# A fused four-layer block: where layer A's small work runs, how the first filling is paced, and another order

**Profiler page.** One profiled execution on the slowest core, in us unless ns is written; L12 is line 12 of the kernel. 1 busy time (PEld: TensorE's weight loads), 2 busy tenths in 40 slices (PEclk: granted clock), 3 DMA queues, 4 the chain that ended last, 5 costly groups with the idle time before them and its releaser, 6 DMA issues.

```text
span 131.4 us, 3323 instructions; the slowest of 8 cores (130.8 to 131.4 us)
## 1 busy us (share of the span) xinstructions
PE 120.5 (92%) x1126; PEld 90.0 (68%) x1126; DVE 105.2 (80%) x357; ACT 86.5 (66%) x200; POOL 45.1 (34%) x72
## 2 busy tenths in 40 slices
PE   6997979999999999999999699797899999999991
PEld 2344634665589999999964356343546899999990
DVE  3489999864589997899899993897837999979941
ACT  4014599979828954787616799813999595659750
POOL 1362696990500130255020243347133681500000
PEclk9999999999999999999999999999999999999999
DMA  3769910000000000000000000000000000001001
GB/s 105 162 192 247 276 68 5 0 0 5 0 0 7 0 0 2 0 5 0 0 0 5 0 2 0 5 0 0 0 5 5 0 5 0 0 0 44 3 0 40
DMA packets 1968, 3.91 MB, mean 30 GB/s; under 512 B 160, under 2 KB 1184, under 8 KB 1952
## 3 DMA queue, kind: packets, MB, share of 16 engines
q1 hardware_dynamic: 1664, 3.09, 8.4%
q10 hardware_dynamic: 288, 0.61, 2.1%
HBM read 3.44 MB, written 0.26 MB: 28 GB/s over the span
## 4 chain that ended last, share of the span: by engine, by line
PE 70%; DVE 10%; ACT 9%; issue 6%; POOL 2%; DVEq 0%; POOLq 0%; ACTq 0%
PE psum L678 11%; PE psum L512 9%; PE psum L606 8%; PE psum L658 7%; PE psum L660 6%; PE psum L659 6%; PE psum L668 6%; DVE qs L992 5%; ACT probs L752 5%; PE psum L593 3%; PE psum L537 3%; PE psum L543 2%; PE psum L617 2%; PE psum L636 2%; PE psum L573 2%
## 5 line engine op out<-in xcount | busy, mean ns | idle before, releaser
L752 ACT ACTIVATE probs<-psum 128x1024 f32<-128x1024 f32 x32 | 31.0, 1036 | 4.3 <-PE psum L593 4.2
L773 ACT ACTIVATE probs<-psum,half_gates 128x128 f32<-128x128 f32 x72 | 22.0, 369 | 10.8 <-PE psum L660 8.2
L512 PE MATMUL psum<-warm 128*128 128x512 bf16 x62 | 20.1, 431 | 4.0 <-DVE warm L895 1.2
L658 PE MATMUL psum<-w_hi,x_hi 128*128 128x256 f32 x72 | 22.5, 313 | 0.0
L1171 DVE SCALAR_TENSOR_TENSOR probs<-probs,half_squares,psum 128x128 f32<-128x128 f32 x72 | 21.0, 340 | 0.4
L992 DVE TENSOR_REDUCE qs<-psum 128x4 fp32r<-128x1024 f32 x16 | 19.0, 1220 | 1.9 <-PE psum L573 1.8
L678 PE MATMUL psum<-w,probs 128*128 128x128 f32 x144 | 20.2, 277 | 0.0
L815 POOL TENSOR_TENSOR rstd<-vare,minus_half 128x2 f32<-128x2 f32 x8 | 5.7, 718 | 42.1 <-DVE vare L924 42.1
L660 PE MATMUL psum<-w_hi,x_lo 128*128 128x256 f32 x72 | 20.1, 280 | 0.0
L659 PE MATMUL psum<-w_lo,x_hi 128*128 128x256 f32 x72 | 20.1, 279 | 0.0
L678 PEld LDWEIGHTS psum<-w,probs 128*128 128x128 f32 x144 | 18.0, 191 | 0.1
(11 more groups left out here) (119 smaller groups left out, 204.7 us busy)
## 6 DMA issues: line engine op xcount, KB each, us to landing
w<-in_w SPq DMA_DIRECT2D x3, 576.0 KB, 6.4
late<-in_late SPq DMA_DIRECT2D x1, 776.0 KB, 8.9
small<-in_small ACTq DMA_DIRECT2D x1, 344.0 KB, 5.6
front<-in_front ACTq DMA_DIRECT2D x1, 256.0 KB, 3.4
x<-in_x SPq DMA_DIRECT2D x2, 128.0 KB, 4.5
out<-x SPq DMA_DIRECT2D x2, 128.0 KB, 2.3
```

What stands on the lines that cost most here:

```text
L512: pe.matmul(banks(step)[:, 0:512], warm[:, 0:P], warm[:], start=True, stop=True)
L658: pe.matmul(to_c, x_hi_c, hi, start=True, stop=False)
L752: act.activation(probs[s][:, 2 * (g % 4):2 * (g % 4) + 2, :, :].rearrange("p j c s -> p (j c s)"), banks(("scores", layer, s, g // 2), g % ...
L773: ins = act.activation(to[:, c, :], of[:, c, :], ACT.Tanh, scale=half_gates[s][:, c, e:e + 1])
```

**Old kernel.**

- time, median of 3 (lowest, highest): 133.5 us (133.37, 133.69)
- the profiled execution's own time; its span: 133.17 us; 131.4 us
- busy share of the span: PE, DVE, ACT, POOL: 92%, 80%, 66%, 34%
- of PE's busy time, filling matmuls (62): 20.1 us
- PE busy in 0 to 10, 34 to 64, 64 to 96 us: 8.57, 30.0, 27.6 us
- DVE busy in 64 to 96 us: 27.18 us of 32
- x of sequence 0 lands; of sequence 1 lands: before 4.33 us; before 6.75 us
- GpSimd zeroes v and key slots of s 0; key slots alone: 6.22 to 8.74 us; 7.79 to 8.74 us

**Reference program.**

```python
x = x + attn_a(layernorm(x), Wqkv, bqkv, Wproj, bproj, qn_w, kn_w)
x = x + ffn(layernorm(x), gate_w, w1, w2, w3, w1s, w2s, w3s)
x = x + attn_b(layernorm(x), Wq, Wk, Wv, Wo, lambdas)
x = x + ffn(layernorm(x), gate_w, w1, w2, w3, w1s, w2s, w3s)

# attn_a, 16 heads of 8: q and k go through rms_norm, q * qn_w, k * kn_w
out = softmax(q @ k.T / sqrt(8)) @ v;  return out @ Wproj.T + bproj
# ffn: one shared expert and the 2 best of 8 routed ones
scores = softmax(xt @ gate_w.T);  top_scores, sel = top_k(scores, 2)
h = silu(xe @ w1[e]) * (xe @ w3[e]);  out += h @ w2[e]   # xe = xt * top_score
# attn_b, 8 heads of two halves: rotary q and k, softmax each half,
# probs[0] - lam * probs[1], then @ v, a norm of each head, @ Wo.T
```

**Change tried.**

- q's scaling in layer A goes from VectorE to GpSimd, and the copies of layer A's transposed keys from ScalarE to VectorE.
- The start has 8 filling matmuls, not 9; then one after x has landed, and one after each of x's first two statistics signals, where three ran on x's landing. IDLE has 59 matmuls with the start in all, not 62; two, not four, ahead of the first transposes.
- The zeroing of slots stands first in GpSimd's and VectorE's lists, but for sequence 1's keys, which stay near 15 us.
- The router's logits are no longer scaled into SBUF: maxima, indices and differences read PSUM, and the exponential takes 1/std as its scale, in two instructions.
- PLAN, ROOM and IDLE are new for all layers. In layer A the second key half of each sequence is turned later; in H the last four experts of sequence 0 come later among those of sequence 1.

```diff
-        "fill_q": ((0.60,), (17.28,)),
+        "fill_q": ((0.60,), (1.46,)),
-        "fill_k": ((8.44,), (14.71,)),
+        "fill_k": ((1.77,), (14.96,)),
-        "fill_v": ((6.87,), (15.60,)),
+        "fill_v": ((2.66,), (0.21,)),
...
-        "k_turn": ((13.51, 14.10), (22.20, 22.58)),
-        "kt_keep": ((14.29, 15.15), (24.17, 24.65)),
+        "k_turn": ((13.34, 17.56), (18.55, 27.37)),
+        "kt_keep_a": ((13.96, 18.18), (19.13, 27.95)),
...
-WARM_START, WARM_NORM = 9, 3
+WARM_START = 8
...
-    ("x_turn", "A", 0, 0): 4, ("project", "A", 0, 0): 1, ("x_turn", "A", 1, 0): 2, ("project", "A", 1, 0): 4,
+    ("x_turn", "A", 0, 0): 2, ("project", "A", 0, 0): 3, ("x_turn", "A", 1, 0): 1, ("project", "A", 1, 0): 6,
...
+            if name == "logits":
+                return shift_sb.upto(layer, s), idx_sb.upto(layer, s)
...
                 pe.wait_ge(x_loaded[0], 16)
-                keep_warm(first, WARM_NORM)
+                keep_warm(first, 1)
+                for n in range(2):
+                    pe.wait_ge(*mv_sb.upto("A", 0, n + 1))
+                    keep_warm(first, 1)
...
                     act.wait_ge(*shift_sb.upto(layer, s))
-                    act.activation(power[s][:], shifted[s][:], ACT.Exp).then_inc(pow_sb.of(s), 1)
+                    act.wait_ge(*rstd_sb.upto(layer, s, 1))
+                    for c in range(CHUNKS):
+                        ins = act.activation(power[s][:, c, :], shifted[s][:, c, :], ACT.Exp, scale=rstd[s][:, c:c + 1])
+                    ins.then_inc(pow_sb.of(s), 1)
...
+                def q_scale(layer, s, i):
+
+                    pool.wait_ge(scales_ready, 1)
+                    pool.wait_ge(*qkv_sb.upto(layer, s))
+                    pool.tensor_tensor(qk[s][:, 0, :].rearrange("p (c d) -> p c d", c=CHUNKS), qkv[s][:, 0, :, :],
+                                      qk_scale[:].unsqueeze(1).broadcast_to([P, CHUNKS, DIM]), ALU.mult).then_inc(q_scaled.of(s), 1)
...
+                def kt_keep_a(layer, s, p):
+                    dve.wait_ge(*kt_mm.upto(layer, s, p + 1))
+                    dve.tensor_copy(half(kt[s], p), banks(("k_turn", layer, s, p))).then_inc(kt_sb.of(s), 1)
...
-                def lg_keep(layer, s, i):
-                    dve.wait_ge(*lg_mm.upto(layer, s))
-                    of = banks(("logits", layer, s, 0))[:, 0:CHUNKS * E].rearrange("p (c e) -> p c e", e=E)
-                    dve.wait_ge(*rstd_sb.upto(layer, s, 1))
-                    for c in range(CHUNKS):
-                        ins = dve.tensor_scalar(lg[s][:, c, :], of[:, c, :], rstd[s][:, c:c + 1], None, ALU.mult)
-                    ins.then_inc(lg_sb.of(s), 1)
...
-                    for c in range(CHUNKS):
-                        ins = dve.max(top[s][:, c, :], lg[s][:, c, :])
-                    ins.then_inc(lg_sb.of(s), 1)
+                    for c in range(CHUNKS):
+                        ins = dve.max(top[s][:, c, :], logits_of(layer, s)[:, c, :])
+                    ins.then_inc(top_sb.of(s), 1)
```

More of the change, by code:

```diff
@@ L54 @@
         "stats": ((4.80,), (6.70,)),
[L55 to L62, removed]
-        "fill_q": ((0.60,), (17.28,)),
+        "aggregate": ((5.33,), (9.16,)),
+        "guard": ((6.02,), (9.46,)),
+        "rstd": ((6.25,), (9.92,)),
@@ L64 @@
+        "norm": ((5.63,), (9.53,)),
+        "x_turn": ((6.21,), (10.11,)),
+        "xt_keep": ((6.63,), (10.86,)),
+        "project": ((7.11, 7.76), (11.62, 12.48)),
+        "qkv_keep": ((8.11, 8.63), (12.47, 13.44)),
+        "fill_q": ((0.60,), (1.46,)),
         "identity_copy": ((6.09,), ()),
-        "fill_k": ((8.44,), (14.71,)),
+        "fill_k": ((1.77,), (14.96,)),
         "scales": ((7.12,), ()),
-        "shifts": ((9.82,), (18.57,)),
-        "lam_exp": ((57.94,), ()),
-        "lam": ((76.73,), ()),
@@ L81 @@
-        "w_high": ((20.79,), (22.70,)),
-        "wo_scale": ((18.30,), ()),
-        "w_low": ((23.94,), (27.20,)),
-        "k_turn": ((13.51, 14.10), (22.20, 22.58)),
-        "kt_keep": ((14.29, 15.15), (24.17, 24.65)),
[L86 to L99, removed]
+        "shifts": ((11.59,), (17.10,)),
@@ new lines @@
+        "lam_exp": ((48.65,), ()),
+        "lam": ((50.89,), ()),
+        "square": ((9.28, 9.60), (14.08, 14.41)),
+        "sums": ((9.92, 10.24), (14.56, 14.88)),
+        "root": ((10.36, 10.67), (15.00, 15.32)),
+        "over": ((10.68, 11.00), (15.79, 16.05)),
+        "rms": ((11.26, 12.08), (16.31, 17.25)),
+        "q_scale": ((10.57,), (14.28,)),
+        "fill_v": ((2.66,), (0.21,)),
+        "split": ((11.73, 13.09), (16.76, 20.96)),
+        "lo": ((12.41, 13.60), (17.58, 21.47)),
@@ new lines @@
+        "v_keep": ((15.85,), (24.04,)),
+        "bias": ((27.00,), (23.38,)),
+        "w_high": ((19.73,), (22.15,)),
+        "wo_scale": ((38.26,), ()),
+        "w_low": ((24.40,), (27.66,)),
+        "k_turn": ((13.34, 17.56), (18.55, 27.37)),
+        "kt_keep_a": ((13.96, 18.18), (19.13, 27.95)),
+        "q_turn": ((14.48, 16.98), (22.71, 25.82)),
+        "qt_keep": ((15.19, 17.58), (23.38, 28.55)),
+        "scores": ((16.24, 18.03, 20.01, 21.67), (24.17, 26.85, 29.59, 31.25)),
+        "exps": ((16.80, 17.71, 18.62, 19.52, 20.55, 21.45, 22.36, 23.26),
+                   (24.70, 25.61, 27.38, 28.55, 30.12, 31.03, 32.74, 33.64)),
@@ L100 @@
+        "values": ((19.01, 20.64, 23.17, 24.70), (28.05, 30.22, 32.15, 34.77)),
+        "ot_keep": ((21.30, 21.75, 24.28, 25.80), (30.58, 31.67, 35.09, 35.93)),
+        "o_turn": ((22.27, 26.32), (33.53, 36.47)),
+        "over_sums": ((23.98, 26.96), (34.75, 37.24)),
+        "tokens": ((24.61, 27.25), (35.72, 37.53)),
+        "a_turn": ((27.75,), (38.32,)),
+        "at_keep": ((28.29,), (38.74,)),
+        "out_project": ((29.06,), (39.25,)),
+        "residual": ((29.70,), (40.04,)),
     },
@@ L101 @@
     "F": {
[L102 to L139, removed]
@@ L140 @@
-        "residual": ((50.29,), (64.86,)),
+        "stats": ((30.16,), (40.89,)),
+        "aggregate": ((30.91,), (41.42,)),
+        "guard": ((31.60,), (42.35,)),
+        "rstd": ((33.67,), (42.58,)),
+        "norm": ((31.21,), (41.96,)),
+        "x_turn": ((31.79,), (43.58,)),
+        "xt_keep": ((32.47,), (44.00,)),
+        "high": ((32.21,), (44.27,)),
+        "low": ((33.00,), (44.79,)),
+        "logits": ((33.15,), (44.96,)),
+        "tops": ((33.77,), (45.57,)),
+        "shifted": ((34.54,), (46.71,)),
@@ new lines @@
+        "index": ((34.16,), (46.85,)),
+        "gate_exp": ((35.00,), (46.97,)),
+        "picks": ((34.68,), (47.81,)),
+        "masks": ((34.92,), (48.00,)),
+        "chosen": ((36.27,), (49.55,)),
+        "total": ((35.47,), (47.74,)),
+        "share": ((35.66,), (49.48,)),
+        "share_rstd": ((36.68,), (49.84,)),
+        "weights": ((36.75,), (49.75,)),
+        "gates": ((36.95,), (50.35,)),
+        "squares": ((37.16,), (51.14,)),
+        "up": ((33.97, 35.77, 36.91, 37.62, 38.54, 40.13, 41.50, 42.21, 43.80),
+                   (46.00, 50.03, 50.74, 51.45, 52.37, 54.37, 55.74, 57.55, 58.26)),
@@ new lines @@
+        "tanh": ((35.34, 37.36, 37.90, 39.01, 40.65, 41.19, 42.41, 43.22, 44.80),
+                   (47.84, 51.34, 51.88, 52.84, 53.38, 55.28, 57.13, 58.46, 59.26)),
+        "raised": ((36.35, 38.53, 38.86, 39.71, 41.62, 42.93, 43.27, 44.12, 46.38),
+                   (48.51, 52.01, 52.98, 53.95, 54.29, 56.40, 58.73, 59.13, 60.50)),
+        "hidden": ((37.74, 39.19, 40.38, 42.42, 43.60, 44.45, 44.97, 45.86, 47.22),
+                   (48.97, 52.47, 53.44, 54.62, 55.88, 56.85, 59.46, 59.98, 60.95)),
@@ new lines @@
+        "hid_turn": ((39.70, 39.92, 41.29, 43.37, 45.78, 46.71, 46.92, 47.14, 48.26),
+                   (49.81, 55.52, 56.45, 57.11, 57.33, 58.96, 60.82, 61.48, 62.76)),
+        "hid_keep": ((40.12, 40.38, 42.95, 44.53, 46.20, 47.31, 47.58, 48.38, 48.71),
+                   (50.23, 55.94, 56.87, 57.67, 59.00, 59.80, 61.50, 61.90, 63.18)),
+        "down": ((40.84, 42.92, 44.51, 45.34, 47.36, 47.81, 48.47, 48.92, 49.37),
+                   (55.08, 56.67, 59.18, 60.00, 61.04, 62.32, 62.98, 63.43, 63.88)),
@@ L141 @@
+        "residual": ((50.02,), (64.59,)),
     },
     "B": {
[L143 to L184, removed]
+        "stats": ((50.47,), (65.04,)),
+        "aggregate": ((51.22,), (65.57,)),
+        "guard": ((51.92,), (67.39,)),
+        "rstd": ((52.15,), (67.62,)),
@@ new lines @@
+        "norm": ((51.52,), (65.87,)),
+        "x_turn": ((52.15,), (66.45,)),
+        "xt_keep": ((52.57,), (66.87,)),
+        "project": ((53.08, 53.72), (68.18, 69.20)),
+        "qkv_keep_b": ((53.92, 54.57), (69.03, 70.05)),
+        "rope": ((55.88, 56.56), (70.77, 71.80)),
+        "rope_sin": ((55.19, 55.53), (71.45, 74.91)),
+        "rope_sum": ((57.37, 57.70), (74.58, 75.37)),
+        "split": ((58.04, 58.38), (75.71, 76.05)),
+        "lo": ((58.73, 59.40), (76.40, 77.43)),
+        "v_keep": ((60.08,), (77.07,)),
@@ new lines @@
+        "k_turn": ((59.63, 64.32), (77.30, 79.28)),
```

(138 more changed lines are left out.)

**Outcome.** Slower: a run takes 1.7% more time than it did.

The kernel got slower: the ratio to the kernel before is 1.0167, with a 95% interval from 1.0127 to 1.0207, which is 2.2 us on 133.5. That ratio compares the two runs (135.54 and 136.03 us) in which neither die as a whole was slower than the other; the median of all four was 136.83 us. The profiled run took 135.54 us, and its slowest core's span is 133.7 us.

A forecast was written before the change was run, and what follows sets the result against it. The prediction took the kernel to be bound by its chain, not one engine's total, with the start acting at once. Its sum was 133.5 - 1.1 + 0.4 = 132.8 us, range 131.6 to 134.1.

The forecast's parts named there:

- 1.1 us are won at the start: Start: filling paced by x's statistics signals lets x's first transposes begin near 6.3 us, 1.1 us earlier, reaching the exponentials.
- Zeroing early takes away the 1.19 us of VectorE's weight scaling: Ahead of the first kept qkv: zeroing before x lands removes the 1.19 us scaling delay, so the 1.1 us carries on.
- VectorE's key copies and ScalarE's relief cancel: Layer A: ScalarE loses 1.14 us of copies; VectorE gains them, sheds 0.41 us of q scaling per sequence; counted as cancelling.
- The new order in B and H costs 0.4 us: Layers B and H: the new order holds back sequence 0's last experts, charged at 0.4 us.
- Raw logits are mostly hidden: Routers: two tiny operations fewer in each, one more on ScalarE, mostly hidden under TensorE's experts; no time in the sum.
- The way to the other side: VectorE's layer A key copies eat the early gain; sequence 1 waits for sequence 0's experts: 134.0 us; slower given 0.24.

**Why the prediction was wrong.**

The forecast was 132.8 us, 0.7 us less than before; the kernel took 135.5 to 136.0 us. The main cause is the new order of layers B and H, with the banks and fillings that belong to it. With these alone put back, cores that keep TensorE's full clock (a mean granted clock of 0.995 or more) took 130.8 us against 132.4 us, 1.6 us less. The second cause is that TensorE's granted clock fell to its lower level for a while on 7 of 16 cores (8 of 160 in the kernel before), on the three that were profiled in layer B, and a core with a fall took 133.7 us against 132.4 us. The slowest core sets the time. The medians of the slowest core add up: 131.7 us before; 0.55 us less, 131.15 us, for the slowest core at full clock with the old order in B and H; 1.75 us more, 132.9 us, with the new one; 1.05 us more, 133.95 us, for the falls. That is 2.25 us, and the measured ratio gives 2.2 us. The forecast had 1.1 us less, 0.4 us more and nothing in these three places.

- **"1.1 us are won at the start."** The mechanism was right, but the size was off: filling had held the first transposes, and pacing it by x's statistics freed them, by 0.6 us (6.72 to 6.11 us, medians of eight cores; five more kernels with the same start had 6.17 to 6.61 us). The 1.1 us came from the profiled core, which was the last of the eight at that point (7.26 us; the earliest core stood at 6.43 us). Nor did the gain reach the end whole: 1.3 us were won at sequence 0's residual of layer A, but the stretch from there to sequence 1's residual of layer F grew from 35.0 to 36.3 us, and to 35.8 us with B's and H's order put back. The 0.8 us that stay with the old B and H are not their new order's, and no run separates what costs them.
- **"Zeroing early takes away the 1.19 us of VectorE's weight scaling."** It did: 0.23 us after. But before, only three of eight cores, the profiled one among them, had lost that time (1.02 to 1.19 us; 0.23 to 0.30 us on the others). On each of the three, GpSimd's 0.95 us zeroing of the key slots ran beside the scaling, which ended 0.08 or 0.09 us after it; on the other five that zeroing began only when the scaling was over. The Trainium skill, "Trainium Architecture — The Big Picture", in What this means for kernel authors, calls the port pair that VectorE and GpSimd share an exclusive lock; the trace agrees, and once the zeroing ran ahead of x, no core was held up.
- **"VectorE's key copies and ScalarE's relief cancel."** Nearly, at full clock: with all layers in the old order and the local changes kept, the cores took 131.4 us against 131.2 us. But it was counted apart from the early start, and there it wasn't apart: the key copies stood ahead of the query copies on VectorE, TensorE waited 1.24 us for those, and the first exponentials began at 17.86 us instead of 17.65 us. The new order of A and F turns the second key half later; with it, and B and H in the old order, 0.4 us of the early start reaches the end (130.8 us at full clock).
- **"The new order in B and H costs 0.4 us."** This is the term that failed: it was 1.6 us. It was priced from where the last experts stand in H, and there it was about right: from sequence 1's residual of B to that of H the kernel took 18.34 us instead of 17.97 us. But nothing was taken from layer B, although layer B waits between its engines where F and H fill TensorE. B's new order cost 0.5 us where its first steps run beside layer F, and 0.8 us from there to sequence 1's residual of B (44.89 us instead of 44.06 us). Its first maxima of sequence 1 came 0.65 us later, and of the program's own work on TensorE 1.08 us was left over for the end, where TensorE was full.
- **"Raw logits are mostly hidden."** No run tries this alone, and none contradicts it: the scalings of the logits on VectorE are gone, the exponential takes two instructions of 299 ns instead of one of 232 ns, and the kernel with all local changes and the old order was within 0.2 us of before at full clock.
- **The clock was not in the sum at all.** Before, the granted clock was full in every slice of the profiled run, and no term was set for it. It was near an edge: the kernel before lost it on 8 of 160 cores, its runs without a fall took 133.25 to 133.54 us, and those with one took 133.88 to 135.04 us. In the changed kernel four fillings (0.2 to 0.4 us each) set into the weak stretch of layer B brought the falls down to 1 of 32 cores, which shows that TensorE's idle time there caused them. But the falls are not the new order's alone: with B's and H's order put back they still came on 19 of 80 cores, in the profiled run behind a wait of 0.75 us that the kernel before has too, and with the order of all layers put back on 10 of 32. What makes them more frequent there than before stays open.
- **The way to the other side** named VectorE's key copies and sequence 1 waiting at the end, with 134.0 us. The direction was there, but most of the loss lay in layer B, and the falls were missing.

What stays open is which placements in B make up its 1.3 us, and how much of it is order, banks or fillings. Putting back only sequence 1's key and query preparation in B made it worse (133.0 us at full clock): the keys were split 2.3 us earlier, and the maxima still came 0.4 us later.

**What to carry to other kernels.**

A new order has to be priced in the stage that waits between engines, by the step that paces it, and not only where the last engine is full: work that slips there is done at the end instead (here 1.08 us of TensorE's, which had no idle time left from 110 us on). Where all cores must finish, look at every core before taking a duration from the slowest one's page, and treat short idle times of TensorE in a row (here 0.43, 0.38 and 0.44 us) as a risk to its clock on some of the cores. A filling needs a PSUM bank that is free at that moment; where three fillings waited for one, they made the idle time longer, 1.33 us instead of 0.75 us.

**What the runs showed of the hardware.**

A single fall of the clock takes 0.013 off a core's mean granted clock and, in the changed kernel, costs 1.3 us of 132.4 us. It hits some cores and not others although all run the same list: in the profiled run cores 0 and 2 were both busy 1.57 and 1.18 us in the two windows before 84 us, and only core 2 fell. No run shows why the one and not the other.
